# Where a vector engine sums softmax rows, and when start-up weights are requested, in a transformer block on one core

## The chip, the core and the metric

The kernel runs on one core of one Trainium2 chip. The metric is the device time of one execution in microseconds (us). The engines are named as the profile names them: PE (TensorE, matmuls; PEld is its weight load), DVE (VectorE), ACT (ScalarE), POOL (GpSimd) and SP (SyncE, here only a queue that issues DMAs). They run side by side and meet through semaphores; each works off its own instructions strictly in order.

## The reference

128 sequences of 128 tokens with 256 features go through one block: quantised self-attention, quantised cross-attention on a context, and a gated feed-forward network, each behind a layer norm and with a residual.

```
h1 = ln(x);            x = attn(h1, h1, ..., 1) + x
h2 = ln(x);            x = attn(h2, context, ..., 2) + x
a, g = split(ln(x) @ ff_w1 + ff_b1);  x = a * gelu(g) @ ff_w2 + ff_b2 + x

attn: q, k, v from 256x256 weights, 16 heads of 16 features
      sim  = fq(q) @ fq(k).T * 16**-0.5          # fq: rounded to 8 bits
      attn = softmax(sim)                        # exp, row sum, division
      out  = fq(attn) @ fq(v), then @ wo + bo
```

## The kernel before

**Tiling.** Four sequences (512 tokens) form a group; there are 32 groups. The program is a software pipeline of iterations -1 to 34. In iteration i the first attention works on group i, the second on group i-1, the feed-forward network on group i-2 (its last product and the store on i-3), and q1, k1, v1 of group i+1 are made ahead. Iterations 3 to 30 are one hardware loop, the others are written out. An iteration has 16 steps.

**Halves.** In each step one half (8 heads of one sequence) goes through softmax: steps 0 to 7 belong to the first attention, 8 to 15 to the second. For half t the work is: scores on PE (L531, into one of two PSUM buffers S), row maximum on DVE (L775) and its scaling, called shift (L782), 8 exponentials on ACT (L614, into one of two buffers ex), row sums (part of them by ACT's accumulator, the rest by DVE, L799: `ACT_SUMS`, 2 of 2 parts by ACT in steps 0 to 3 and 15, 1 in steps 8, 9, 10, 12, 13, 14), the reciprocal on DVE (L807), the normalisation to 8 bits on POOL (L984, 8 instructions, here called norm t), a DMA transpose from pn to pt issued by SP, and the product with v on PE (L547, here pv t). The reciprocal stands alone behind a wait that two halves earlier POOL has finished. The exponentials of half t wait for norm t-2, since they write over its ex; the scores of half t wait for the exponentials of half t-2.

**Jobs.** Beside the half, each step has jobs of a table, `JOBS`. Each job's product lies in one of three PSUM banks L (taken in turn), and the job three places further down the table waits for its evacuation. Around the change:

```
step 8:  up 0, up 1, ln1T 0, ln1T 1     step 12: up 4, up 5, k1 0
step 9:  wo1 2, up 2, up 3              step 13: k1 1, up 6
step 10: q1 0, q1 1                     step 14: up 7, v1 0, wo2 0
step 11: wo1 3, gate 4 to gate 7        step 15: v1 1, wo2 1, down 0
```

ln1T (ctxT, ln2T, ln3T) are transposes on PE (L442), evacuated twice: ACT copies a high part (L629), and DVE, behind it, makes the low part (L832). q and k are evacuated by ACT (L639) and cast by DVE a step later (L819, L821, L822); gate by ACT (gelu, L642, which needs another function table than the exponentials); up by DVE (L872); v by DVE (L842 or L845) with two casts behind it (L852); wo1, wo2 and down by DVE (L860, L866, L877).

**Orders written out by hand.** PE in step t: in even steps the scores of t+1; the first jobs; in even steps the scores of t+2; the other jobs; pv t-2. ACT in step t: exponentials of t, in two parts, with the high parts of transposes between them only where a transpose is the step's first job; the product o of three steps before; the evacuations; the layer norms. DVE in step t (`body`): row sum and reciprocal of half t-1; layer norm statistics; evacuations put off from the step before (wo2, down); row maximum of t+1; the first one or two evacuations in some steps; shift of t+1; casts of the step before's q and k; the remaining evacuations. POOL in step t: norm t-1, then the layer norm's rstd chain (L995 to L1000) in steps 1, 4 and 5, and residuals with bias in steps 4, 12 and 15 (L1003; xr in step 15).

**Start.** ACT's queue issues 18 small parameter loads, the last of them ff_b1, laid out one number to a packet. SP's queue issues four 256 KB weights into ex, the first x, both halves of ff_w1, four further weights, ff_w2, and, from the first iteration, x again as xr. DVE waits for all 18 parameter loads (`par_in`), releases PE's products of weights with layer norm offsets (L412, L422), takes the statistics of x, scales and splits the four first weights into two parts (L721 to L732, `split_first`), and then enters the iterations. PE waits for the whole split (`w_split`) before it transposes x in step 8 of iteration -1. ff_w1 and the second four weights are first read by PE in steps 0 to 2 of iteration 0 (L412, from 61.72 us on).

Of the kernel before, what the change touches and what calls it, by code (L numbers as in the profile page):

```python
# [63 lines left out]
    [("up", 7), ("v1", 0), ("wo2", 0)],  # L64
    [("v1", 1), ("wo2", 1), ("down", 0)],
]
FIRST_FULL = 3
NL = 3
SLOT = {job: n for n, job in enumerate(job for step in JOBS for job in step)}
# [85 lines left out]
def build(nc, a, out):  # L155
    ctx = ExitStack()
    with ctx:
# [97 lines left out]
        def of_group(view, g):  # L255
            if isinstance(g, int):
                return view[g]
            return view[bass.ds(g, 1)].rearrange("o s b d -> (o s) b d")
# [6 lines left out]
        def run(eng, body):  # L265

            for i in range(-1, FIRST_FULL):
                body(Iteration(i, i))
# [68 lines left out]
        @block.sync  # L337
        def _(sp):

            sp.sem_inc(out_done, 16)  # L340

            def load_proj(n):

                for j, k in enumerate(PROJ[n]):
                    sp.dma_start(stage[n][:, j * C * D:(j + 1) * C * D].rearrange("p (c n) -> p c n", c=C),
                                 a[w_dram[k]].rearrange("(c p) n -> p c n", p=P)).then_inc(w_in[n], 16)

            load_proj(0)
            sp.dma_start(xin[:, :, :], of_group(x_v, 0)).then_inc(x_in, 16)
            for c in range(C):  # L350
                sp.dma_start(stage[2 + c], a["ff_w1"][c * P:(c + 1) * P, :]).then_inc(w_in[2], 16)
            load_proj(1)

            sp.dma_start(W2[:, :, :], a["ff_w2"].rearrange("(f p) n -> p f n", p=P)).then_inc(w2_in, 16)

            def store(it, g, s):

                wait_emptied(sp, it.earlier() if s == 0 else it, "down", 2 * s)
                sp.sem_inc(sp_waited, 1)
                wait_emptied(sp, it, "down", 2 * s + 1)  # L360
                sp.sem_inc(sp_waited, 1)
                sp.dma_start(of_group(out_v, g)[:, 2 * s:2 * s + 2, :], xb3[:, 2 * s:2 * s + 2, :]).then_inc(out_done, 16)

            def turn(it, t):
                n, r = it.duo(t), t % 2

                sp.wait_ge(norm_done, n + 1)
                sp.sem_inc(sp_waited, 1)
                wait(sp, pv_done, n - 1)
                sp.sem_inc(sp_waited, 1)  # L370
                sp.dma_start_transpose(pt[:, r, :, :], pn[:, r, :].bitcast(F16)).then_inc(pt_in[r], 16)

            def body(it):
                i = it.i
                for t in range(STEPS):
                    b, bt = it.back(t - 2)
                    if b.has_duo(bt):
                        turn(b, bt)
                    if t == 1 and it.has(1) and it.has(0):

                        wait(sp, job_done, it.job("ctxT", 1) + 1 if it.has(-1) else it.jobs_before())
                        sp.sem_inc(sp_waited, 1)
                        sp.dma_start(xin[:, :, :], of_group(x_v, i + 1)).then_inc(x_in, 16)
                    if t == 3 and it.has(-3):
                        store(it, i - 3, 0)
                    if t == 8 and it.has(-3):
                        store(it, i - 3, 1)
                    if t == 10 and it.has(0):

                        wait(sp, job_done, it.job("ln1T", 1) + 1 if it.has(1) else it.job("ctxT", 1) + 1)  # L390
                        sp.sem_inc(sp_waited, 1)
                        sp.dma_start(xin[:, :, :], of_group(ctx_v, i)).then_inc(ctx_in, 16)
                    if t == 13 and it.has(1):

                        if it.has(0):
                            wait_emptied(sp, it, "wo1", 3)
                            sp.sem_inc(sp_waited, 1)
                            wait_emptied(sp, it, "wo1", 2)
                        sp.sem_inc(sp_waited, 1)
                        sp.dma_start(xr[:, :, :], of_group(x_v, i + 1)).then_inc(xr_in, 16)  # L400

            run(sp, body)
            sp.wait_ge(out_done, NG * 2 * 16 + 16)
# [3 lines left out]
        def _(pe):  # L407
# [143 lines left out]

            def body(it):
                if it.like == -1:
                    pe.wait_ge(w_split, 1)
                if it.like == 1:
                    pe.wait_ge(w_split, 2)
                if it.like == 2:
                    pe.wait_ge(w2_in, 16)
                for t in range(STEPS):

                    f, ft = it.ahead(t + 1)
                    if t % 2 == 0 and f.has_duo(ft):
                        scores(f, ft)
                    b, bt = it.back(t - 2)
                    jobs = it.step_jobs(t)

                    head = 0 if t % 2 == 0 and jobs and jobs[0][0][:2] == "wo" else 1
                    for j in jobs[:head]:
                        job(it, *j)

                    tail = 3 if jobs and jobs[0][0].endswith("T") else 2
                    for j in jobs[head:tail]:
                        job(it, *j)
                    f, ft = it.ahead(t + 2)
                    if t % 2 == 0 and f.has_duo(ft):
                        scores(f, ft)
                    for j in jobs[tail:]:
                        job(it, *j)
                    if it.like == 0 and t < 3:
                        raw_products(it, t)  # L580
                    if it.like == 0 and t == 3:
                        pe.wait_ge(raw_read, 1)
                    if b.has_duo(bt):
                        pv(b, bt)

# [98 lines left out]
        def _(dve):  # L684
            done = [0]

            def chain(ins):

                ins.then_inc(const_done, 1)
                done[0] += 1  # L690
                dve.wait_ge(const_done, done[0])
# [44 lines left out]
            def split_first():  # L736

                dve.wait_ge(raw_done, 1)
                chain(dve.tensor_scalar(v1_bias[:, :], L[1][:, 0:D], inv_delta[:, 2:3], None, ALU.mult))
                for j in range(2):  # L740
                    chain(dve.tensor_scalar(qk_bias[:, j, :], L[0][:, j * C:(j + 1) * C], inv_delta[:, j:j + 1], None, ALU.mult))
                for j in range(4):
                    last = split_proj(0, j)
                last.then_inc(w_split, 1)
# [49 lines left out]
            def row_sum(it, t):  # L794
                n, r = it.duo(t), t % 2
                dve.wait_ge(exp_done, (n + 1) * 2)
                m = 8 - 4 * ACT_SUMS[t]
                if m:
                    dve.tensor_reduce(total[:, r, 0:m], heads(ex[:, r, 0:m * P]), AX.X, ALU.add).then_inc(total_done, 1)  # L799

            def sum_inverse(it, t):
                n, r = it.duo(t), t % 2
                if ACT_SUMS[t] < 2:
                    dve.wait_ge(total_done, total_count(it, t))

                wait(dve, norm_done, n - 1)
                dve.reciprocal(inv_total[:, r, :], total[:, r, :]).then_inc(inv_done, 1)  # L807

            def cast(it, kind, arg):

# [122 lines left out]
            def body(it):  # L933
                for t in range(STEPS):
                    b1, t1 = it.back(t - 1)
                    if b1.has_duo(t1):
                        row_sum(b1, t1)
                        sum_inverse(b1, t1)
                    layer_norms(b1, t1)
                    for j in b1.step_jobs(t1):  # L940
                        if late(b1, t1, *j):
                            job(b1, *j)

                    f, ft = it.ahead(t + 1)
                    if f.has_duo(ft):
                        row_max(f, ft)
                    jobs = [j for j in it.step_jobs(t) if not late(it, t, *j)]
                    turns = 2 if jobs and jobs[0][0].endswith("T") else 0
                    if t % 2 and jobs and jobs[0][0] == "wo1":
                        turns = 1  # L950
                    for j in jobs[:turns]:
                        job(it, *j)
                    if f.has_duo(ft):
                        max_shift(f, ft)
                    for kind, arg in b1.step_jobs(t1):
                        if kind in ("q1", "k1", "q2", "k2"):
                            cast(b1, kind, arg)
                    for j in jobs[turns:]:
                        job(it, *j)

            dve.wait_ge(x_in, 16)
# [94 lines left out]
```

## Time and profile before

| | us |
|---|---|
| median of 3 runs | 2942.2 (2940.13 to 2952.57) |
| the profiled execution | 2950.93 |
| its span | 2949.1 |
| PE busy | 2598.0 (88%) |
| POOL busy | 2274.4 (77%) |
| ACT busy | 2200.0 (75%) |
| DVE busy | 2125.0 (72%) |
| chain that ended last | POOL 33%, PE 31%, ACT 14%, issue 10%, DVE 6%, DMA 6% |

The span runs from the first to the last instruction of the program in one profiled execution; all durations of the sections below are from that one. A matmul's end is modelled, so back-to-back matmuls overlap in the records. In the timelines a row is one instruction, or several alike merged (x8); the bracket is the engine's idle time before it and what ended that. "Idle <-issue" is time in which the engine's queue waited for nothing that the profile shows.

### The profile page before, as it was taken

How to read it: one execution, taken by the hardware profiler on the slowest of the kernel's cores; microseconds unless marked ns; L12 is line 12 of the kernel's file. 1: busy time of each engine (PE TensorE's matmuls, PEld its weight loads, DVE VectorE, ACT ScalarE, POOL GpSimd, SP SyncE). 2: the span in 40 equal slices, each digit the busy share in tenths (PEclk: the TensorE clock that was granted, in tenths of full speed). 3: DMA queues.
4: the chain of work that ended last, by engine and by line, in shares of the span. 5: the costliest groups of instructions: out<-in, count | busy, mean ns of one | idle time of the engine just before them, and what ended most of it. 6: DMA issues, size and time to landing. Idle time of an engine off the chain costs nothing.

```text
span 2949.1 us, 65783 instructions
## 1 busy us (share of the span) xinstructions
PE 2598.0 (88%) x16476; PEld 1941.7 (66%) x16476; DVE 2125.0 (72%) x4384; ACT 2200.0 (75%) x8062; POOL 2274.4 (77%) x4582
## 2 busy tenths in 40 slices
PE   4578899999999999999999989999999899999888
PEld 3446666666666666666666666666666666666666
DVE  3776777777777777777777777778777777777652
ACT  2477877777787877778787778877777878777752
POOL 1697887877788887778788778888777888777841
PEclk9679999999999999999999999999999999999999
DMA  3243333333333333333333333333333323333311
GB/s 106 51 80 62 80 72 69 76 79 72 68 79 70 74 72 78 67 75 74 67 77 78 72 72 75 72 72 72 79 73 70 78 61 81 72 75 69 65 33 29
DMA packets 617875, 209.88 MB, mean 71 GB/s; under 512 B 548304, under 2 KB 617296, under 8 KB 617296
## 3 DMA queue, kind: packets, MB, share of 16 engines
q1 hardware_dynamic: 612272, 206.65, 32.0%
q14 instruction: 301, 2.47, 0.3%
q10 hardware_dynamic: 5280, 0.41, 0.2%
q8 instruction: 22, 0.36, 0.0%
HBM read 55.99 MB, written 16.78 MB: 25 GB/s over the span
## 4 chain that ended last, share of the span: by engine, by line
POOL 33%; PE 31%; ACT 14%; issue 10%; DVE 6%; DMA 6%; POOLq 0%; ACTq 0%; DVEq 0%; SPq 0%
POOL pn L984 28%; PE L L450 18%; ACT ex L614 8%; PE L L471 7%; DMA pt<-pn 5%; ACT L614 3%; DVE total L799 3%; PE L L442 2%; POOL xr L1003 2%; POOL rstd L998 2%; PE O L547 1%; PE S L531 1%; ACT hq_hi L629 1%; ACT h L649 1%; DVE bn L903 1%
## 5 line engine op out<-in xcount | busy, mean ns | idle before, releaser
L984 POOL TENSOR_SCALAR pn<-ex,inv_total,inv_delta 128x128 uint8<-128x128 f32 x4096 | 1882.7, 478 | 518.2 <-DVE inv_total L807 508.3
L614 ACT ACTIVATE ex<-S,shift 128x128 f32<-128x128 f32 x4096 | 1310.7, 397 | 369.7 <-POOL pn L984 345.2
L775 DVE TENSOR_REDUCE negmax<-S 128x8 f32<-128x1024 f32 x512 | 621.9, 1215 | 243.8 <-PE S L531 242.8
L614 ACT ACTIVATION_READ_ACCUMULATOR ex<-S,shift 128x1 f32 x2432 | 571.8, 235 | 18.6 <-issue 18.6
L471 PE MATMUL L<-w,y 128*128 128x256 f32 x2048 | 485.7, 392 | 3.4 <-DVE xb L877 1.7
L450 PE MATMUL L<-hf_hi,w_hi 128*128 128x512 f32 x1024 | 436.3, 426 | 4.8 <-ACT gelu L642 3.9
L471 PEld LDWEIGHTS L<-w,y 128*128 128x128 f32 x2048 | 398.7, 199 | 60.1 <-DVE xb L877 3.1
L450 PE MATMUL L<-hf_lo,w_hi 128*128 128x512 f32 x1024 | 406.2, 397 | 0.0
L450 PE MATMUL L<-hf_hi,w_lo 128*128 128x512 f32 x1024 | 405.3, 396 | 0.0
L799 DVE TENSOR_REDUCE total<-ex 128x4 f32<-128x512 f32 (+1 forms) x352 | 273.4, 777 | 81.0 <-ACT ex L614 80.9
L531 PE MATMUL S<-km,qb 32*128 32x256 bf16 x2048 | 205.0, 277 | 137.3 <-ACT ex L614 112.0
L547 PE MATMUL O<-pt,vp 128*32 128x128 f16 x4096 | 214.4, 225 | 110.3 <-DMA pt<-pn 106.4
L547 PEld LDWEIGHTS O<-pt,vp 128*32 128x32 bf16 x4096 | 123.5, 97 | 268.5 <-issue 126.3
L471 PE MATMUL L<-wo,o 128*128 128x256 f32 x1024 | 283.3, 400 | 0.6 <-ACT o L621 0.6
L872 DVE SCALAR_TENSOR_TENSOR y<-L,ff_bias,gelu 128x512 f32<-128x512 f32 x256 | 185.7, 744 | 87.5 <-PE L L450 87.1
L450 PEld LDWEIGHTS L<-hf_hi,w_hi 128*128 128x128 f32 x1024 | 193.6, 189 | 72.3 <-issue 20.3
L639 ACT ACTIVATE q<-L,qk_bias 128x512 int8<-128x512 f32 x192 | 132.0, 714 | 131.7 <-PE L L450 131.7
L642 ACT ACTIVATE gelu<-L,ff_bias 128x512 f32<-128x512 f32 x256 | 168.2, 687 | 82.8 <-PE L L450 82.1
L450 PEld LDWEIGHTS L<-hf_hi,w_lo 128*128 128x128 f32 x1024 | 193.1, 189 | 47.4
L531 PEld LDWEIGHTS S<-km,qb 32*128 32x128 bf16 x2048 | 59.1, 92 | 250.2 <-ACT ex L614 162.3
L450 PEld LDWEIGHTS L<-hf_lo,w_hi 128*128 128x128 f32 x1024 | 193.8, 189 | 39.8
L471 PEld LDWEIGHTS L<-wo,o 128*128 128x128 f32 x1024 | 182.4, 192 | 38.1 <-issue 8.0
(106 smaller groups left out, 4207.4 us busy)
## 6 DMA issues: line engine op xcount, KB each, us to landing
xin<-in_x SPq DMA_DIRECT2D x32, 512.0 KB, 3.6
xr<-in_x SPq DMA_DIRECT2D x32, 512.0 KB, 3.5
xin<-in_ctx SPq DMA_DIRECT2D x32, 512.0 KB, 3.5
out<-xb SPq DMA_DIRECT2D x64, 256.0 KB, 2.2
pt<-pn SPq DMA_TRANSPOSE x512, 3.0
y<-in_ff_w SPq DMA_DIRECT2D x2, 1024.0 KB, 9.8
w<-in_ff_w SPq DMA_DIRECT2D x1, 1024.0 KB, 18.0
ex<-in_a_wq SPq DMA_DIRECT2D x1, 256.0 KB, 3.8
```

The lines of the kernel that those rows point to most:

```text
L442: last = pe.transpose(L[it.bank(kind, c)][:, s * P:(s + 1) * P], src[:, s, c * P:(c + 1) * P], ident_f[:, :])
L450: last = pe.matmul(dst, w(x, c), h(y, c), start=n == 0, stop=n == 3 * blocks - 1)
L471: last = pe.matmul(dst, h(c), w(c), start=c == 0, stop=c == blocks - 1)
L531: last = pe.matmul(S[:, p, c * 256:(c + 1) * 256].rearrange("p (h k) -> p h k", h=2), qb[att][rows, c, s * P:(s + 1) * P], km[att][rows, c ...
L547: last = pe.matmul(O[32 * p:32 * p + 32, c * P:(c + 1) * P], vp[att][:, s, par, 4 * c + p, :], pt[:, r, 4 * q + 2 * c + par, :], start=par ...
L614: last = act.activation(ex[:, r, h * P:(h + 1) * P], S[:, 2 * r + q, (h % 4) * P:(h % 4 + 1) * P], ACT.Exp, bias=shift[:, r, h:h + 1], sca ...
L639: act.activation(q8[:, st, k % 2, :], L[bank][:, :], ACT.Identity, bias=bias).then_inc(emptied[bank], 1)
L642: act.activation(gelu[:, arg % 4, :], L[bank][:, :], ACT.Gelu, bias=ff_bias[:, FB + arg:FB + arg + 1]).then_inc(emptied[bank], 1)
L775: dve.tensor_reduce(negmax[:, r, :], heads(S[:, 2 * r:2 * r + 2, :].rearrange("p a n -> p (a n)")), AX.X, ALU.max, negate=True).then_inc(m ...
L799: dve.tensor_reduce(total[:, r, 0:m], heads(ex[:, r, 0:m * P]), AX.X, ALU.add).then_inc(total_done, 1)
L872: dve.scalar_tensor_tensor(out=y[:, arg, :], in0=L[bank][:, :], scalar=ff_bias[:, arg:arg + 1], in1=gelu[:, arg % 4, :], op0=ALU.add, op1= ...
L984: last = pool.tensor_scalar(low[:, h, :, 0], ex[:, r, h * P:(h + 1) * P], inv_total[:, r, h:h + 1], inv_delta[:, 4 * att + 3:4 * att + 4], ...
```

## The change

The row sum and the reciprocal of half t are issued by DVE within step t instead of at the head of step t+1, for three steps and only where the step's first job is not a transpose: in step 8 in front of the low part of ln1T 0, in step 14 in front of the evacuation of v1 0, in step 15 (reciprocal alone, since ACT makes all its sums) in front of the evacuation of v1 1. In iteration 1 step 8 begins with a transpose, so nothing moves there; step 8's move stands in iterations 2 to 30, 29 of them. SP waits for all 18 parameter loads before it issues ff_w1 and everything behind it. PE may transpose x in iteration -1 as soon as DVE has read the offset products (a first count on `raw_read`), and waits for the split weights only in step 9; the later wait on `raw_read` counts one more.

```diff
--- before.py
+++ after.py
@@ -64,6 +64,7 @@
     [("up", 7), ("v1", 0), ("wo2", 0)],
     [("v1", 1), ("wo2", 1), ("down", 0)],
 ]
+SUM_BEFORE = {8: "ln1T", 14: "v1", 15: "v1"}
 FIRST_FULL = 3
 NL = 3
 SLOT = {job: n for n, job in enumerate(job for step in JOBS for job in step)}
@@ -347,6 +348,7 @@
 
             load_proj(0)
             sp.dma_start(xin[:, :, :], of_group(x_v, 0)).then_inc(x_in, 16)
+            sp.wait_ge(par_in, 16 * 18)
             for c in range(C):
                 sp.dma_start(stage[2 + c], a["ff_w1"][c * P:(c + 1) * P, :]).then_inc(w_in[2], 16)
             load_proj(1)
@@ -551,12 +553,14 @@
 
             def body(it):
                 if it.like == -1:
-                    pe.wait_ge(w_split, 1)
+                    pe.wait_ge(raw_read, 1)
                 if it.like == 1:
                     pe.wait_ge(w_split, 2)
                 if it.like == 2:
                     pe.wait_ge(w2_in, 16)
                 for t in range(STEPS):
+                    if it.like == -1 and t == 9:
+                        pe.wait_ge(w_split, 1)
 
                     f, ft = it.ahead(t + 1)
                     if t % 2 == 0 and f.has_duo(ft):
@@ -579,7 +583,7 @@
                     if it.like == 0 and t < 3:
                         raw_products(it, t)
                     if it.like == 0 and t == 3:
-                        pe.wait_ge(raw_read, 1)
+                        pe.wait_ge(raw_read, 2)
                     if b.has_duo(bt):
                         pv(b, bt)
 
@@ -739,6 +743,7 @@
                 chain(dve.tensor_scalar(v1_bias[:, :], L[1][:, 0:D], inv_delta[:, 2:3], None, ALU.mult))
                 for j in range(2):
                     chain(dve.tensor_scalar(qk_bias[:, j, :], L[0][:, j * C:(j + 1) * C], inv_delta[:, j:j + 1], None, ALU.mult))
+                dve.sem_inc(raw_read, 1)
                 for j in range(4):
                     last = split_proj(0, j)
                 last.then_inc(w_split, 1)
@@ -806,6 +811,11 @@
                 wait(dve, norm_done, n - 1)
                 dve.reciprocal(inv_total[:, r, :], total[:, r, :]).then_inc(inv_done, 1)
 
+            def sums_within(it, t):
+
+                jobs = it.step_jobs(t)
+                return it.has_duo(t) and any(k == SUM_BEFORE.get(t) for k, _ in jobs) and not jobs[0][0].endswith("T")
+
             def cast(it, kind, arg):
 
                 st = int(kind[1]) - 1
@@ -933,7 +943,7 @@
             def body(it):
                 for t in range(STEPS):
                     b1, t1 = it.back(t - 1)
-                    if b1.has_duo(t1):
+                    if b1.has_duo(t1) and not sums_within(b1, t1):
                         row_sum(b1, t1)
                         sum_inverse(b1, t1)
                     layer_norms(b1, t1)
@@ -955,7 +965,10 @@
                     for kind, arg in b1.step_jobs(t1):
                         if kind in ("q1", "k1", "q2", "k2"):
                             cast(b1, kind, arg)
-                    for j in jobs[turns:]:
+                    for n, j in enumerate(jobs[turns:]):
+                        if sums_within(it, t) and j == (SUM_BEFORE[t], jobs[-1][1] if t == 15 else 0):
+                            row_sum(it, t)
+                            sum_inverse(it, t)
                         job(it, *j)
 
             dve.wait_ge(x_in, 16)
```

## Rows read from the trace of the kernel before

**Rows 1.** Timeline of PE, scores of step 10: start, duration, work, idle.

```profile
259.95 0.39 PE L531 MATMUL S<-km,qb 32*128 32x256 bf16 x4 [0.96 <-ACT ex L614]
...
2694.41 0.39 PE L531 MATMUL S<-km,qb 32*128 32x256 bf16 x4 [0.95 <-ACT ex L614]
```

**Rows 2.** Timeline of DVE, 1462 to 1487 us (steps 8 to 11).

```profile
1468.88 1.29 DVE L832 TENSOR_TENSOR hq_lo<-L,hq_hi 128x512 fp32r<-128x512 f32 x2 [1.75 <-ACT hq_hi L629]
1470.08 0.68 DVE L799 TENSOR_REDUCE total<-ex 128x4 f32<-128x512 f32 x1
...
1472.56 1.40 DVE L872 SCALAR_TENSOR_TENSOR y<-L,ff_bias,gelu 128x512 f32<-128x512 f32 x2
1473.88 0.68 DVE L799 TENSOR_REDUCE total<-ex 128x4 f32<-128x512 f32 x1
```

**Rows 3.** Timeline of ACT in the same stretch.

```profile
1464.63 1.40 ACT L614 ACTIVATE ex<-S,shift 128x128 f32<-128x128 f32 x5
...
1474.86 1.40 ACT L614 ACTIVATE ex<-S,shift 128x128 f32<-128x128 f32 x5 [3.10 <-POOL pn L984]
...
1478.65 2.25 ACT L614 ACTIVATE ex<-S,shift 128x128 f32<-128x128 f32 x8
...
1482.21 1.27 ACT L642 ACTIVATE gelu<-L,ff_bias 128x512 f32<-128x512 f32 x2
```

**Rows 4.** Timeline of POOL in the same stretch.

```profile
1471.28 3.48 POOL L984 TENSOR_SCALAR pn<-ex,inv_total,inv_delta 128x128 uint8<-128x128 f32 x8 [7.81 <-DVE inv_total L807]
```

**Rows 5.** Timeline of PE in the same stretch.

```profile
1472.45 0.39 PE L450 MATMUL L<-hf_hi,w_lo 128*128 128x512 f32 x1
...
1477.45 0.39 PE L531 MATMUL S<-km,qb 32*128 32x256 bf16 x4 [0.95 <-ACT ex L614]
1478.04 0.41 PE L547 MATMUL O<-pt,vp 128*32 128x128 f16 x8 [0.19 <-DMA pt<-pn]
...
1483.55 0.40 PE L450 MATMUL L<-hf_hi,w_hi 128*128 128x512 f32 x1
```

**Rows 6.** Timeline of DVE, 1412 to 1425 us (steps 14, 15 and 0).

```profile
1417.18 0.78 DVE L852 CAST vp<-v 128x256 bf16<-128x256 int8 x2
1420.26 0.20 DVE L807 RECIPROCAL inv_total<-total 128x8 f32<-128x8 f32 x1 [2.31 <-issue]
...
1423.75 0.20 DVE L807 RECIPROCAL inv_total<-total 128x8 f32<-128x8 f32 x1
```

**Rows 7.** Timeline of POOL, 1394 to 1425 us.

```profile
1414.96 3.66 POOL L984 TENSOR_SCALAR pn<-ex,inv_total,inv_delta 128x128 uint8<-128x128 f32 x8 [1.46 <-DVE inv_total L807]
...
1420.93 4.33 POOL L984 TENSOR_SCALAR pn<-ex,inv_total,inv_delta 128x128 uint8<-128x128 f32 x10
```

**Rows 8.** Busy time: PE, PEld, DVE, ACT, POOL; granted clock; DMA.

```profile
1438.00:1443.00 5.00, 5.00 (x21) 4.23 (x21) 4.81 (x15) 4.84 (x20) 4.76 (x12) 0.66 0.30 57
```

**Rows 9.** DMA queues, 0:9, 9:13 and 24:25 us: packets, MB, share.

```profile
q10 hardware_dynamic: 1662, 0.01, 10.2%
...
q10 hardware_dynamic: 220, 0.00, 3.3%
...
q10 hardware_dynamic: 454, 0.00, 26.0%
```

**Rows 10.** Timeline of DVE, 26 to 46 us.

```profile
27.01 0.29 DVE L705 COPY h<-ln_b 128x256 f32<-128x256 f32 x1 [21.38 <-DMA ff_bias<-in_ff_b]
...
33.91 2.79 DVE L721 TENSOR_SCALAR ex<-ex,row_scale 128x256 f32<-128x256 f32 x2
...
37.81 0.61 DVE L721 TENSOR_SCALAR ex<-ex,row_scale 128x256 f32<-128x256 f32 x2
```

**Rows 11.** Timeline of PE in the same stretch.

```profile
41.82 1.94 PE L442 MATMUL L<-ident_f,xin 128*128 128x128 f32 x8 [8.97 <-DVE wo L732]
45.33 0.77 PE L450 MATMUL L<-hq_hi,q_hi 128*128 128x512 f32 x1 [1.57 <-DVE hq_lo L832]
```

**Rows 12.** Timeline of POOL, 30 to 40 us.

```profile
33.94 2.35 POOL L1003 TENSOR_TENSOR xr<-xr,bias_row 128x1024 f32<-128x1024 f32 x1
```

## The prediction

> **What bounds the kernel now.** I read the page's chain first: POOL and PE share it almost evenly, so no engine bounds alone, and only an edit that shortens a place where the chain changes engines can pay. Then I went through one iteration, about 87 us, engine by engine. In step 10 PE has finished q1 1 at 1476.50, stands 0.95 us until the exponentials of half 10 are done, and 0.19 us more for the transposed half 8 [rows 5]. The same wait stands in each of the 29 iterations 2 to 30 [rows 1]. Backwards: the exponentials of half 10 started at 1474.86 after 3.10 us of waiting for norm 8 [rows 3]; norm 8 started at 1471.28 after 7.81 us without an inverse [rows 4]; and DVE summed half 8 only at 1470.08, behind both low parts of ln1T [rows 2], though its exponentials, started at 1464.63, were through at about 1467.2 (those of half 10 took 2.6 us, 1474.86 to 1477.45 [rows 3, 5]). That is the delay which the first part of the change attacks. PE had 0.95 + 0.19 = 1.14 us to win there.
>
> **Step 8.** Removed from the head of step 9 and put in front of the low parts: one row sum (0.68) and one reciprocal (0.20), 0.91 with the gap between them. DVE stood idle for 1.75 us before the first low part, until 1468.88 [rows 2], so they run from about 1467.2 to 1468.1 in that hole; were it gone, they would put 0.9 on the low parts, for which q1 waits. Norm 8 started 0.3 behind its reciprocal; it now starts at 1468.4 instead of 1471.28 and ends at 1471.9 (3.48 long [rows 4]). What is late next for the exponentials of half 10 is shift 10, which stands behind a row maximum and an evacuation on DVE and ended at about 1472.65, just before the up evacuations [rows 2]; with 0.9 less ahead of it, 1471.75. So they start at 1471.9, 2.9 earlier, and end at 1474.5, before q1 1 does. SP issues transpose 8 2.9 earlier too (its ctx load, queued in step 10 behind it, likewise), and pv 8, which came 3.3 behind norm 8's end, could start at 1475.2. Both waits of PE go: 1.14.
>
> Not all of it arrives. Gate 7 starts at 1483.55 [rows 5] and writes the bank of gate 4, which ACT's gelu empties from 1482.21 to 1482.9 [rows 3]. With PE 1.14 earlier gate 7 would be due at 1482.4. That gelu follows a table load and the exponentials of half 11, and these, at 1478.65 [rows 3], start on the end of norm 9, whose sum DVE began at 1473.88 behind the two evacuations of up [rows 2]. The first of them moves up by 0.9, the second can't start before PE's last matmul of up 3, started at 1472.45, is out at 1472.84 [rows 5]: sum 9 comes at 1473.5, 0.35 earlier, and the gelu ends at 1482.55. Gate 7 then starts at 1482.6, 0.95 earlier. The bounds: 0.6 if norm 9 doesn't move, 1.14 if the bank never matters. I take 0.95, as each term of it stands in rows; behind gate 7 its gelu, the table load, the exponentials of half 12 and k1 follow as one chain. 29 x 0.95 = 27.6 us (17.4 to 33).
>
> **Steps 14 and 15.** Norm 14 waits 1.46 us for its inverse [rows 7], since sum 14 stands behind v1 0's evacuation and its two casts; put ahead of them, it frees norm 14 at most 1.46 earlier, by my estimate 1.3, as a norm starts 0.15 or more behind the one before. Reciprocal 15 stands behind the loop's branch, where DVE idles 2.31 us for its instructions and starts at 1420.26 [rows 6]; it comes about 3.5 earlier. But POOL only passes this on as far as inverse 0: norm 15 starts at 1420.93 and norm 0 right behind it at 1424.4 [rows 7], while inverse 0 is there at 1423.95 [rows 6] and norms start 0.23 to 0.3 behind an inverse. Of 1.3 us, 0.15 is left. Against it: v1 0's evacuation comes 0.9 later (who waits is wo2 1, three jobs on, behind another product), and v1 1's 0.2 to 0.3 later, since reciprocal 15 waits for exponentials that end about when DVE gets there; the branch, wo2 1, down 0, row maximum 1 and inverse 0 are queued behind that, while 0.20 goes from behind the branch. Net 0, from -0.3 to +0.15 an iteration.
>
> The two casts of v1 0 now run beside norm 14. Those of v1 1 did: they took 0.78 and the norm 3.66 where norm 8 took 3.48 [rows 4, 6, 7], so about 0.2 of slack goes, of 1.15 at hand. The Trainium skill (Advanced Engine Details and Errata, VectorE Performance Modes) is harsher: DVE's two-port operations and POOL's instructions block each other. By that both pairs of casts would lengthen POOL's chain in full (rival e).
>
> **The start.** DVE waits 21.38 us, until 27.01, for the parameters [rows 10]. Their queue had 1,662 packets through by 9 us, then 220 in the 4 us in which ff_w1's rows went beside it, but 454 in one us when the other queue ran dry [rows 9]. With SP silent after x, 3,618 of the page's 5,280 packets are left at 9 us; at 454 a us that is 8.0, plus 0.4 for landing: 17.4, 9.6 earlier. Bounds: 3.5 (only the 4 us at 55 a us go), and 11.4 if the queue takes over all 624 packets that both moved in that us [rows 9]. I take 9.6, nearest to the row without rivals.
>
> Then the split. PE's transposes began at 41.82 when it was over, and q1 at 45.33 [rows 11]; with the transposes and ACT's copies done during the split, only the two low parts (1.29 [rows 2]) stand between: 2.2 saved. Also, xr's bias sum on POOL ran from 33.94 for 2.35 [rows 12], and beside it DVE's first pair of scalings took 2.79 instead of 0.61 [rows 10]. xr is now requested last, 4.5 MB behind the parameters, and lands when the split is over: 2.2 more. I take 4.4 (2.2 to 4.4). The start gives 14.0 (5.7 to 15.8).
>
> Late weights cost nothing: they and xr were in by 33.94, so within 30.5 us of the request; from 17.4 that is 47.9 at worst, and PE reads ff_w1 first at 61.72, less 14, 47.7. The Trainium skill (DMA: Bandwidth & Descriptors, Rules for kernel authors) advises the opposite of this edit, to issue a DMA early and wait late. By that rule the start would gain nothing from the late request.
>
> **The sum.** 27.6 + 0 + 14.0 = 41.6 us. The profiled execution took 2950.9 (span 2949.1), 8.7 above the median of the runs shown. From it 2909.3 follows; set against the median of 2942.2, 2900.6. 0.5% of this kernel, about what a measurement can tell from no change, is 14.7 us.
>
> **The rivals.** (a) *The bank decides, or the parameters stay slow*: norm 9 doesn't move (17.4), or the start gives only 5.7 + 2.2. For it: ACT's queue in the start may be bound by itself, as the row of 454 still had company. The first gives 2911, the second 2907, both 2917. 0.16.
>
> (b) *More comes through*: PE keeps all 1.14, POOL's 0.15 too, the start 15.8. 29 x 1.29 + 15.8 = 53: 2889. Less half-clock time (see d) would add to it. 0.12.
>
> (c) *The loop gives it back*: pv 1 starts on POOL's norms 14, 15, 0, 1 in a row; if DVE's later way over the branch delays inverse 0 as much as PE has gained, only the start is left: 2942.2 - 14 = 2928. Against it: that needs 0.95, the moved work is 0.3. 0.12.
>
> (d) *Slower, by the clock*: in the stretch 1438 to 1443, behind PE's longest idle time, the granted clock was 0.66 on average, between its levels of 1.2 and 2.4 GHz [rows 8]; 5 x 0.34 = 1.7 us of matmul time lost, there in front of slack. With another period it may fall elsewhere. Should it fall in every iteration on steps 8 to 13, where PE has next to no slack, it costs 29 x 1.7 = 49: slower by 8 us, 2950, or 2958 with the start at its lower 5.7. It decides from 41.6 / 29 = 1.43 us an iteration. Against it: PE will idle less in these steps than before. 0.06.
>
> (e) *Casts and norms shut each other out*: 0.78 for v1 1's casts and about as much for v1 0's, 1.5, against 1.15 of slack: 0.35 an iteration, 10 us, 2911. Against it: the norm beside the casts grew by 0.18 only [rows 4, 7]. It is what the Trainium skill's rule above would make of the moved casts. 0.04.
>
> **How the numbers follow.** The forecast itself has 0.50. The range takes in (a) with both misses, (e), most of (b), and the clock's share either way (an estimate: a quarter of the 49 us of (d), 12): 2884 to 2924; outside lie (c) and (d), 0.18. Faster by over 0.5% (below 2927.5): 0.50 + 0.16 + 0.12 + 0.04 + a third of (c), 0.86. Slower by over 0.5%: half of (d) and a little, 0.03. Within: 0.11.
>
> **What would show it.** Right: reciprocal 8 within 1.2 us of the end of its exponentials; no PE wait in front of scores 12 and pv 8; gate 7 about 1 us earlier and the period down from 87.0 to 86.0; norm 14 without a wait, norm 0 waiting for inverse 0; the first DVE operation behind the parameters near 17.4, and q1 near 31.4. Wrong: a wait of the low parts or of q1 behind the sum; PE idle before gate 7 that eats the gain; a wait for pv 1 that has grown beyond its 2.3 us; parameters landing after 22; half clock in each iteration.

## The result, and the profile after

The changed kernel takes 2898.64 us (median of 4 runs, 2891.36 to 2902.22) against 2941.9: a ratio of 0.985, 95% interval 0.9838 to 0.9861. That is 43.3 us less; 41.6 were forecast, from 2942.2 to 2901. The profiled execution, whose rows stand below, took 2897.67 us with a span of 2895.9. The profiled executions of before, `e2_start` and `e3_14_15` took 8 to 9 us more than the medians of their kernels, those of the other kernels with several runs at most 2.7, so that a difference between two traces is not that between two medians: it is 53.2 us here. Of these 53.2, 15.4 lie ahead of the exponentials of half 8 in iteration 2, 34.2 in the 29 iterations behind them, and 3.6 behind those.

**Step 8.** The iteration shown starts its exponentials of half 8 at 1433.46, the one shown of before at 1464.63 [rows 3]. DVE, ACT, POOL and PE in steps 8 to 11, each from its timeline:

```profile
1436.03 0.69 DVE L804 TENSOR_REDUCE total<-ex 128x4 f32<-128x512 f32 x1
1436.75 0.20 DVE L812 RECIPROCAL inv_total<-total 128x8 f32<-128x8 f32 x1
1437.70 1.29 DVE L842 TENSOR_TENSOR hq_lo<-L,hq_hi 128x512 fp32r<-128x512 f32 x2 [0.74 <-ACT hq_hi L633]
...
1441.80 0.75 DVE L882 SCALAR_TENSOR_TENSOR y<-L,ff_bias,gelu 128x512 f32<-128x512 f32 x1 [0.44 <-PE L L452]
1442.46 0.68 DVE L804 TENSOR_REDUCE total<-ex 128x4 f32<-128x512 f32 x1
```

```profile
1433.46 1.40 ACT L618 ACTIVATE ex<-S,shift 128x128 f32<-128x128 f32 x5
...
1440.79 1.40 ACT L618 ACTIVATE ex<-S,shift 128x128 f32<-128x128 f32 x5 [0.21 <-DVE shift L787]
...
1447.16 2.17 ACT L618 ACTIVATE ex<-S,shift 128x128 f32<-128x128 f32 x8 [1.11 <-POOL pn L997]
...
1450.64 1.84 ACT L646 ACTIVATE gelu<-L,ff_bias 128x512 f32<-128x512 f32 x3
```

```profile
1437.24 3.45 POOL L997 TENSOR_SCALAR pn<-ex,inv_total,inv_delta 128x128 uint8<-128x128 f32 x8 [4.36 <-DVE inv_total L812]
```

```profile
1445.26 0.39 PE L533 MATMUL S<-km,qb 32*128 32x256 bf16 x4
1445.59 0.41 PE L549 MATMUL O<-pt,vp 128*32 128x128 f16 x8
...
1451.39 0.50 PE L452 MATMUL L<-hf_hi,w_hi 128*128 128x512 f32 x1
...
1452.98 0.41 PE L549 MATMUL O<-pt,vp 128*32 128x128 f16 x8
```

The sum runs at 1436.03, 2.57 us behind the start of its exponentials (it was 5.45 [rows 2, 3]), in the hole ahead of the low parts, which keep 0.74 us of it and begin 4.24 us into the iteration, as before (4.25). Norm 8 is 2.87 us earlier. The exponentials of half 10 now wait 0.21 us, and for the shift, as foreseen. PE has no idle time before scores 12 and pv 8, where it had 0.95 and 0.19 [rows 5]. The evacuation of up 3 waits for PE, sum 9 is 0.25 earlier in the iteration, and gelu 4, the first of three from 1450.64, holds gate 7 until 1451.39: that is 0.99 earlier in the iteration than before, behind 0.14 us without a matmul, and the first of them takes 0.1 longer; so pv 9, at 1452.98, stands 19.52 us behind the iteration's start where it stood 20.41. 0.89 us an iteration come out of step 11; 0.95 were forecast. The mean period of the 29 iterations fell from 86.96 to 85.78, below the 86.0 foretold.

**Steps 14, 15 and the loop's branch**, in the same iteration, DVE and POOL:

```profile
1467.74 0.67 DVE L804 TENSOR_REDUCE total<-ex 128x4 f32<-128x512 f32 x1
...
1471.80 0.20 DVE L812 RECIPROCAL inv_total<-total 128x8 f32<-128x8 f32 x1
...
1472.73 2.51 DVE L862 CAST vp<-v 128x256 bf16<-128x256 int8 x2
1475.82 0.42 DVE L876 TENSOR_TENSOR x<-L,xb 128x256 f32<-128x256 f32 x1 [0.58 <-issue]
```

```profile
1468.94 3.61 POOL L997 TENSOR_SCALAR pn<-ex,inv_total,inv_delta 128x128 uint8<-128x128 f32 x8 [0.17 <-issue]
1472.52 2.35 POOL L1016 TENSOR_TENSOR xr<-xr,bias_row 128x1024 f32<-128x1024 f32 x1
1474.85 3.63 POOL L997 TENSOR_SCALAR pn<-ex,inv_total,inv_delta 128x128 uint8<-128x128 f32 x8
1479.61 1.73 POOL L997 TENSOR_SCALAR pn<-ex,inv_total,inv_delta 128x128 uint8<-128x128 f32 x4 [1.13 <-DVE inv_total L812]
```

Norm 14 has lost its wait of 1.46 [rows 7], and norm 0 (1479.61) has won one: 1.13 us for inverse 0. So POOL's lead is handed over to that wait, as forecast, except that 0.15 of it was to be left. What was not: the casts of v1 1 took 2.51 us instead of 0.78 [rows 6], because POOL's bias sum (1472.52 for 2.35), which used to start only when they were done (1418.59, while DVE stood at the branch), now runs beside them. It shows as DVE's busy time on the page: 2195.9 us, against 2142.4 in `e4_step8_start`, the same kernel without the moves of steps 14 and 15, with as many instructions. PE's wait for pv 1 has not grown: it is 2.1 us in the mean of the iterations without a stretch at 1.2 GHz, and was 2.3.

**The start**, DVE, PE and POOL, and ACT's DMA queue from 10 to 12 and from 14 to 16 us (packets, MB, share):

```profile
17.13 0.29 DVE L709 COPY h<-ln_b 128x256 f32<-128x256 f32 x1 [11.50 <-DMA ff_bias<-in_ff_b]
...
24.15 0.61 DVE L725 TENSOR_SCALAR ex<-ex,row_scale 128x256 f32<-128x256 f32 x2
```

```profile
26.34 1.94 PE L444 MATMUL L<-ident_f,xin 128*128 128x128 f32 x8 [3.38 <-ACT xin L653]
31.12 0.77 PE L452 MATMUL L<-hq_hi,q_hi 128*128 128x512 f32 x1 [2.83 <-DVE hq_lo L842]
```

```profile
32.15 2.38 POOL L1016 TENSOR_TENSOR xr<-xr,bias_row 128x1024 f32<-128x1024 f32 x1 [8.06 <-DMA xr<-in_x]
```

```profile
q10 hardware_dynamic: 402, 0.00, 10.0%
...
q10 hardware_dynamic: 1823, 0.27, 106.7%
```

The parameters are in at 17.13 instead of 27.01 [rows 10], the first scalings take 0.61 instead of 2.79, and q1 starts at 31.12 instead of 45.33 [rows 11]: 14.2 us. The first norm is at 46.74 instead of 61.57.

**The clock.** Busy time in the stretch behind pv 1, in three iterations in a row of the kernel before, then in four of the changed one (the figure behind POOL's is the granted clock, 1 for 2.4 GHz, 0.5 for 1.2):

```profile
1263.00:1269.00 6.00, 5.75 (x32) 4.70 (x33) 5.79 (x18) 4.90 (x20) 5.76 (x14) 0.72 0.37 87
1351.00:1357.00 6.00, 6.00 (x46) 4.71 (x43) 5.64 (x17) 5.23 (x23) 5.69 (x14) 1.00 0.35 71
1437.00:1443.00 6.00, 5.73 (x32) 4.65 (x33) 5.79 (x18) 4.84 (x20) 5.76 (x14) 0.72 0.36 86
```

```profile
1064.00:1070.00 6.00, 6.00 (x26) 4.80 (x26) 5.81 (x18) 5.65 (x24) 5.47 (x14) 0.72 0.45 85
1150.00:1156.00 6.00, 6.00 (x31) 5.06 (x28) 5.79 (x18) 5.12 (x21) 5.69 (x14) 0.72 0.36 72
1237.00:1243.00 6.00, 6.00 (x40) 4.80 (x39) 5.81 (x17) 5.76 (x26) 5.47 (x13) 1.00 0.46 87
1322.00:1328.00 6.00, 6.00 (x43) 4.69 (x44) 5.80 (x19) 5.17 (x22) 5.60 (x14) 1.00 0.37 72
```

Before, every second iteration had a stretch at 1.2 GHz here, 14 of the 29 from step 8 of iteration 2 to step 8 of iteration 31; after, 8 of 29. Worked out from the starts of the exponentials of half 8, an iteration without such a stretch ("clean" below) took 86.56 us before and 85.47 after, one with it 87.38 and 86.56.

### The profile page after: what moved, and what is told of

It is laid out like the page before. It is cut to its first block, busy times and chain, and to the rows that moved or that the text cites. A ratio compares the mean times of both kernels' runs of the same rounds, so it can differ in the third digit from the quotient of the medians.

```text
span 2895.9 us, 65784 instructions
## 1 busy us (share of the span) xinstructions
PE 2588.4 (89%) x16476; PEld 1926.7 (67%) x16476; DVE 2195.9 (76%) x4384; ACT 2200.2 (76%) x8062; POOL 2262.5 (78%) x4582
## 4 chain that ended last, share of the span: by engine, by line
POOL 28%; PE 27%; ACT 19%; issue 15%; DVE 9%; DMA 2%; DVEq 0%; ACTq 0%; POOLq 0%; SPq 0%
POOL pn L997 25%; PE L L452 15%; ACT ex L618 12%; PE L L473 6%; PE L L444 3%; DVE total L804 2%; ACT L618 2%; POOL rstd L1011 2%; DMA pt<-pn 2%; ACT hq_hi L633 2%; PE S L533 1%; PE O L549 1%; DVE hq_lo L842 1%; ACT gelu L646 1%; DVE bn L913 1%
## 5 line engine op out<-in xcount | busy, mean ns | idle before, releaser
L618 ACT ACTIVATION_READ_ACCUMULATOR ex<-S,shift 128x1 f32 x2432 | 565.8, 233 | 45.9 <-issue 45.9
L473 PE MATMUL L<-w,y 128*128 128x256 f32 x2048 | 474.7, 386 | 3.4 <-DVE xb L887 1.7
L473 PEld LDWEIGHTS L<-w,y 128*128 128x128 f32 x2048 | 390.1, 194 | 57.1 <-DVE xb L887 3.1
L787 DVE TENSOR_SCALAR shift<-negmax,score_scale 128x8 f32<-128x8 f32 x512 | 197.4, 386 | 11.7
```

The source lines that it names most:

```text
L473: last = pe.matmul(dst, h(c), w(c), start=c == 0, stop=c == blocks - 1)
L618: last = act.activation(ex[:, r, h * P:(h + 1) * P], S[:, 2 * r + q, (h % 4) * P:(h % 4 + 1) * P], ACT.Exp, bias=shift[:, r, h:h + 1], sca ...
L787: dve.tensor_scalar(shift[:, r, :], negmax[:, r, :], score_scale[:, t // 8:t // 8 + 1], None, ALU.mult).then_inc(shift_done, 1)
```

## The experiments

Each kernel is the changed one with the edit shown, or the kernel before with one part of the change. The columns below are worked out from each trace: the start of the exponentials of half 8 in iteration 2; the 29 iterations behind it; of these, how many have a stretch at 1.2 GHz; and the mean of one iteration without it.

```
                     time, ratio to before (95%)        to it. 2   29 it.  1.2 GHz  clean
before               2942                                 247.1   2521.7     14    86.56
changed              2898.6  0.985  (0.9838, 0.9861)      231.7   2487.5      8    85.47
e1_step8             2908.8  0.9892 (0.9877, 0.9907)      248.9   2482.4      5    85.44
e2_start             2926.6  0.9944 (0.9931, 0.9958)      234.6   2521.2     14    86.56
e3_14_15             2944.9  1.0011 (1.0002, 1.002)       247.5   2528.4     17    86.70
e4_step8_start       2893.2  0.9837 (0.9824, 0.9851)      232.3   2481.7      4    85.45
e9_steps_8_9         2889.8  0.9822 (0.9809, 0.9835)      234.7   2476.1     11    85.01
e7_sum_twice         2900.1  0.9855 (0.984,  0.987)       233.3   2487.7      8    85.54
e10_15, e11_14       2930.6 each, one run                235.0, 233.5   2516.6, 2514.8   13, 12   86.37, 86.32
e5_load_wait         2935.5, one run, another chip       234.6   2518.8     13    86.49
e6_pe_early          2945.8, one run, another chip       245.6   2521.1     14    86.43
e8_xr_early          2916.9, one run, another chip       237.0   2497.7     14    85.75
```

The kernel before took 2937.7 us in its one run on that other chip. What lies behind the 29 iterations took 175.6 to 180.5 us, in step with how much of it ran at 1.2 GHz (13.7 to 23.9 us), in kernels with and without each part of the change. A single run, which is also a profiled one, therefore settles a row, and not a few microseconds of the whole.

**Step 8 alone** (`e1_step8`): `SUM_BEFORE = {8: "ln1T"}`, the edits of the start undone.

> The kernel before with the sum and reciprocal of half 8 moved, nothing else. My theory (PE in step 10 gains 0.95 us and the exponentials of half 12 come 0.9 us earlier, 29 times): 26 to 28 us faster than before, about 2915; norm 8 about 2.9 us earlier, PE with no idle time before the scores of half 12, period down by about 0.9. Rival (the loop gives it back unless steps 14 and 15 clear POOL's way too): under 8 us faster, with a longer wait for pv 1.

33.8 us faster, more than expected, and against the rival. The clean iteration fell by 1.12, which is 32.5 us in 29. Between the two traces these iterations differ by 39.3; the other 6.8 are the clock's: 14 iterations with a stretch at 1.2 GHz took 0.82 us longer each in the kernel before, 5 of them 0.95 longer here.

**The start alone** (`e2_start`): `SUM_BEFORE = {}`.

> The kernel before with the two edits of the start alone (SP's wait, PE's earlier transposes). My theory: the first norm at 46.7 instead of 61.6 and the whole of these 14.8 us kept to the end, about 2927. Rival (the late weights hold the first iterations back, or the half clock of the first 250 us takes it back): the exponentials of half 8 in iteration 2 less than 12 us earlier than 247.1. Period unchanged at 86.96.

16.0 us faster; first norm at 47.67, iteration 2 at 234.6, 12.5 earlier, which is just the theory's side of the line, and an unchanged iteration. The late weights hold nothing back. The way to iteration 2 varies by itself: `e1_step8`, whose start is that of before, got there at 248.9, and of these ways 109 to 119 us run at 1.2 GHz.

**Steps 14 and 15 alone** (`e3_14_15`): `SUM_BEFORE = {14: "v1", 15: "v1"}`, the start undone.

> The kernel before with the moves of steps 14 and 15 alone. My theory: norm 14 1.3 us earlier without any wait, norm 0 unmoved, since inverse 0 comes when it came; no change of the time, within 5 us of 2942. Rival (POOL's chain from norm 14 to norm 1 bounds the loop): 1.3 x 30 = 39 us faster. Rival (DVE comes later over the loop's branch and puts it on inverse 0): 3 to 9 us slower.

2.4 us slower, an interval just above 1. POOL's chain doesn't bound: norm 14 comes 1.32 us earlier and norm 0 0.14 later. Scores 2 and inverse 0 come 0.20 later.

**Without steps 14 and 15** (`e4_step8_start`): `SUM_BEFORE = {8: "ln1T"}`.

> The changed kernel without the moves of steps 14 and 15. My theory: the sum of the step 8 and start parts, 41 to 43 us faster than before, the same as the changed kernel within 4 us (2897 to 2902). If steps 14 and 15 carry a part of the change's gain, it is slower than the changed kernel by that part; if they cost what the later evacuations cost, it is 3 to 6 us faster than the changed kernel.

2893.2, 49.3 faster than before and 5.4 less than the changed kernel, though the two intervals overlap. The two parts measured alone, 33.8 and 16.0, add up to 49.8. Steps 14 and 15 carry no part of the gain. Their clean iterations differ by 0.02 only; the 5.8 us between their 29 iterations are mainly the clock's, 8 against 4.

**One of the two** (`e10_15` with `{15: "v1"}`, `e11_14` with `{14: "v1"}`, both with the start).

> The changed kernel with the move of step 15 alone (and the start). My theory (this move costs: reciprocal 15 waits for its exponentials, and the loop's branch comes later on DVE): scores 2 and inverse 0 0.1 to 0.2 us later than in the kernel before, norm 14 unmoved, loop period without half clock 86.7 instead of 86.56. Rival (step 14's later evacuation of v1 0 costs): nothing moves here.

> The changed kernel with the move of step 14 alone (and the start). My theory: norm 14 1.3 us earlier, everything from half 0 on unmoved, period without half clock 86.56. Rival: 86.7, with inverse 0 0.2 us later.

My theory of which move costs missed. Step 15 alone leaves scores 2 and inverse 0 within 0.01 us; step 14 alone puts them 0.07 later; both together (e3) 0.20. The clean iterations, 86.37 and 86.32 and not 86.7, are even shorter than before, but this difference comes up in steps 2 to 5, behind all of the moved work. In the means of the clean iterations the wait that I named is there: in `e10_15` the evacuation of v1 1 comes 0.22 us later, and so does DVE's first instruction behind the branch; but the reciprocal, 0.20, is no longer queued behind it. With step 14 alone the evacuation is on time and DVE's first instruction behind the branch 0.08 late. With both the evacuation is 0.28 late and DVE 0.40, less the 0.20 of the reciprocal. DVE in step 15 of `e10_15`, then of `e11_14`:

```profile
1488.98 0.20 DVE L812 RECIPROCAL inv_total<-total 128x8 f32<-128x8 f32 x1
...
1489.91 0.50 DVE L862 CAST vp<-v 128x256 bf16<-128x256 int8 x2
1493.09 0.42 DVE L876 TENSOR_TENSOR x<-L,xb 128x256 f32<-128x256 f32 x1 [2.69 <-PE L L473]
```

```profile
1488.53 2.73 DVE L862 CAST vp<-v 128x256 bf16<-128x256 int8 x2
1491.91 0.20 DVE L812 RECIPROCAL inv_total<-total 128x8 f32<-128x8 f32 x1 [0.65 <-issue]
```

With step 15 alone POOL is not early, the casts take 0.50, and DVE stands 2.69 us at the branch (the row names PE, but the product evacuated there was out over 4 us before). With step 14 alone the casts take 2.73 beside the bias sum, but DVE then stands only 0.65: its queue, presumably, has gone over the branch meanwhile. From the start of v1 1's evacuation to DVE's first instruction behind the branch it is 3.88 us with short casts, before and in `e10_15`, and 3.97 and 4.00 with long ones, in `e11_14` and `e3_14_15`. Of the 2 us by which the casts grow, about 0.1 arrives.

**The sum doubled** (`e7_sum_twice`): ahead of the moved sum of half 8,

```diff
+                            if t == 8:
+                                dve.wait_ge(exp_done, (it.duo(t) + 1) * 2)
+                                dve.tensor_reduce(spare[:, 0:4], heads(ex[:, 0, 0:4 * P]), AX.X, ALU.add)
                             row_sum(it, t)
```

> The changed kernel with a second row sum of half 8 (0.68 us, into a tile that nobody reads) ahead of the real one. My theory (the moved sum lies in DVE's 1.75 us hole ahead of the low parts, and norm 8 may come up to about 1 us later before PE sees it): norm 8 0.7 us later, low parts, gate 7 and period unmoved, time within 3 us of 2898.6. Rival (each part of a us of norm 8 counts, or the low parts come later): 0.7 x 29 = 20 us slower.

```profile
1436.98 0.69 DVE L973 TENSOR_REDUCE spare<-ex 128x4 f32<-128x512 f32 x1
1437.58 0.68 DVE L805 TENSOR_REDUCE total<-ex 128x4 f32<-128x512 f32 x1
...
1438.65 1.29 DVE L843 TENSOR_TENSOR hq_lo<-L,hq_hi 128x512 fp32r<-128x512 f32 x2 [0.15 <-ACT hq_hi L634]
```

The low parts still wait 0.15 us for ACT, norm 8 comes 0.59 later than in the changed kernel, and pv 9 stands at 19.52 us of the iteration in both. 2900.1 against 2898.6: the hole covers the sum, even two, and PE doesn't see norm 8's last half microsecond.

**Sum 9 moved too** (`e9_steps_8_9`):

```diff
-SUM_BEFORE = {8: "ln1T", 14: "v1", 15: "v1"}
+SUM_BEFORE = {8: "ln1T", 9: "up"}
-... j == (SUM_BEFORE[t], jobs[-1][1] if t == 15 else 0):
+... j == (SUM_BEFORE[t], {15: jobs[-1][1], 9: 3}.get(t, 0)):
```

> The start edits and step 8's move, none of steps 14 and 15, and a new one: the sum and reciprocal of half 9 in step 9 in front of the evacuation of up 3. My theory (PE's idle 0.14 us before gate 7, which I read as the wait for gelu 4 behind norm 9, is all that is left of step 8's saving): norm 9 about 1 us earlier, no idle time before gate 7, the exponentials of half 12 at 21.4 instead of 21.63 us behind those of half 8, 4 to 7 us faster than the kernel with the same start and step 8 alone (2893), about 2888. Rival (gate 7 waits for something else, or the later evacuation of up 3 is waited for): same time as 2893 or slower.

```profile
1435.90 0.67 DVE L804 TENSOR_REDUCE total<-ex 128x4 f32<-128x512 f32 x1
...
1436.79 0.75 DVE L882 SCALAR_TENSOR_TENSOR y<-L,ff_bias,gelu 128x512 f32<-128x512 f32 x1
...
1437.04 5.16 POOL L997 TENSOR_SCALAR pn<-ex,inv_total,inv_delta 128x128 uint8<-128x128 f32 x12 [1.73 <-DVE inv_total L812]
```

Norm 9 is 1.19 us earlier in its iteration, PE's gap before gate 7 is gone, and the exponentials of half 12 start 21.23 us in: 0.40 less, more than the 0.23 expected. 2889.8 us is the lowest of all, 3.4 below `e4_step8_start`, less than expected and with intervals that overlap; clear of the noise it is only against the changed kernel. By the clean iteration (0.44 x 29 = 12.8) it should have been more; 11 iterations with a stretch at the lower clock against 4 took 7 us of it.

**The start's parts** (one run each, on the other chip): `e5_load_wait` has SP's wait alone, `e6_pe_early` PE's earlier transposes alone, both with sums as before; `e8_xr_early` is the changed kernel with xr's first load in front of SP's wait:

```diff
+            sp.dma_start(xr[:, :, :], of_group(x_v, 0)).then_inc(xr_in, 16)
             sp.wait_ge(par_in, 16 * 18)
...
-                    if t == 13 and it.has(1):
+                    if t == 13 and it.has(1) and it.like >= 0:
```

> Of the start edits SP's wait alone; sums as before. My theory: the parameters land at 17.1 instead of 26.7, DVE's first scaling is no longer held (0.6 instead of 2.79 us) since xr comes late, so the split ends 12 us earlier, at 29.7; first norm at about 49.3. Rival (POOL's bias sum is not what held the scaling): the split ends 9.9 us earlier and the scaling takes 2.8.

> Of the start edits PE's early transposes alone; sums as before, no wait on SP. My theory: the transposes run beside the split, q1 starts right behind the two low parts, 2.2 us earlier, first norm at 59.4. Rival (something else bounds q1): less than 1 us.

> The changed kernel with the first xr load put back to the front, ahead of SP's wait. My theory: POOL's bias sum runs beside DVE's first scaling again, which takes 2.8 instead of 0.6 us, and the parameters land 0.5 to 1.5 us later for sharing with 0.5 MB more; first norm 2.5 to 3.7 us later than 46.74. Rival (the long scaling was not POOL's doing): only the later landing shows, first norm under 1.5 us later.

q1 of the first two, then parameters, scaling and q1 of the third with POOL's bias sum:

```profile
33.34 0.77 PE L452 MATMUL L<-hq_hi,q_hi 128*128 128x512 f32 x1 [1.57 <-DVE hq_lo L838]
```

```profile
28.35 0.29 DVE L708 COPY h<-ln_b 128x256 f32<-128x256 f32 x1 [22.72 <-DMA ff_bias<-in_ff_b]
...
44.39 0.77 PE L451 MATMUL L<-hq_hi,q_hi 128*128 128x512 f32 x1 [4.87 <-DVE hq_lo L841]
```

```profile
18.12 0.29 DVE L710 COPY h<-ln_b 128x256 f32<-128x256 f32 x1 [12.50 <-DMA ff_bias<-in_ff_b]
...
25.13 2.67 DVE L726 TENSOR_SCALAR ex<-ex,row_scale 128x256 f32<-128x256 f32 x2
...
34.15 0.77 PE L453 MATMUL L<-hq_hi,q_hi 128*128 128x512 f32 x1 [4.87 <-DVE hq_lo L843]
...
25.04 2.35 POOL L1017 TENSOR_TENSOR xr<-xr,bias_row 128x1024 f32<-128x1024 f32 x1
```

With the wait alone q1 comes 45.33 - 33.34 = 11.99 us earlier, of which 9.82 are the landing (17.19); the other 2.17 are the scaling that is no longer held. With the transposes alone q1 stands 16.04 behind the landing, which came at 28.35 in that run, against 18.32 before: 2.28. Its first norm was at 60.41, not at 59.4, for that later landing. With xr early the scaling is held again (2.67), q1 stands 16.03 behind the landing instead of 13.99: 2.04. The first norm of `e5_load_wait` was at 49.51, for 49.3 expected. That of `e8_xr_early`, at 50.80, is 4.06 later than the changed kernel's, 0.4 us beyond my bound. 3.03 of the 4.06 are there at q1. The rest lies in q1: its matmuls of 512 columns follow each other at 0.43 us for the first 6 in the changed kernel and for the first 11 in `e8_xr_early` and in `e2_start`, and at 0.23 from there on, with a granted clock of 1.00 in all of these stretches. With 6 to 11 such matmuls the first norms of the kernels with one and the same start lie between 46.74 and 47.87.

`e8_xr_early` took 2916.9 us, 18.2 more than the median of the changed kernel, of which the start explains 4 to 5. Between the two traces 5.3 us lie ahead of iteration 2, 10.2 in the 29 iterations and 3.7 behind them. The loop is the same code; its clean iteration is 0.28 longer, nearly all of it from steps 2 to 5, and 14 iterations instead of 8 have a stretch at 1.2 GHz. What sets this is not shown. Against the 2937.7 of that chip's kernel before, `e5_load_wait` was 2.2 us faster and `e6_pe_early` 8.1 slower, so the 12 and 2 us that their rows show at q1 are not seen in single runs of the whole; `e2_start`, with both, shows them.

## Why the prediction was right, and where not

**The number is nearer than its terms.** 41.6 us were forecast and 43.3 measured. By parts, step 8 gave 33.8 for 27.6 (`e1_step8`), the start 16.0 for 14.0 (`e2_start`), and the kernel with the moves of steps 14 and 15 took 5.4 more than the one without, for 0. That the three deviations nearly cancel is luck. About 5 of the 5.4 are the clock's between the two traces.

**Step 8: right, with the term a little too large and its follow-up too small.** The chain of the forecast (sum in the hole, norm 8, shift 10, no wait of PE, the bank of gate 4) shows row by row, `e7` confirms the cover and `e9` the bank. 0.89 us were measured at exponentials 12 for 0.95. But the clean iteration became 1.09 shorter, not 0.89: 0.1 to 0.2 us more come up between steps 2 and 5. Kernels without this move differ from before by 0.08 and 0.14 (`e5`, `e6`) and by about 0.2 (`e10`, `e11`) in the same steps, and `e8` differs from the changed kernel by 0.28 with the same loop, so I don't claim this for the move; it stays open. The wait for pv 1, by which rival (c) would have taken the gain back, did not grow.

**Steps 14 and 15: net zero, right; a collision beside it was sized too small.** The forecast looked for the loss in the wait of reciprocal 15 for its exponentials, 0.2 to 0.3, against the 0.20 that leaves the queue behind the branch: `e10` shows 0.22 and 0.20. The collision of casts and POOL, which I had sized by the 0.18 us that a norm grows beside casts, is 1.7 us per iteration with the bias sum, and costs about 0.1 only because the branch's idle time takes it in. Rival (e) had the collision, but with the wrong partner and the wrong bearer of the cost: beside the bias sum it is DVE's cast that is held, not POOL.

The Trainium skill (Advanced Engine Details and Errata, VectorE Performance Modes) says that GpSimd's instructions and DVE's two-port ones block each other. The traces agree, instruction by instruction. The bias sum is one instruction of 2.35 us, and the first of the two casts beside it takes 2.31, where it took 0.29 alone (`e10`). A norm is eight instructions of about 0.45, and in the kernel before the first cast beside it takes 0.57 and the norm's seventh instruction 0.62. Whether the two inputs of the bias sum matter, or only its length, no run tells.

**The start: 14.0 forecast, 14.2 at q1.** The landing came at 17.13 for 17.4, but not as I had summed it: I took 454 packets a us throughout. By 9 us 1,970 packets were through instead of 1,662. From 10 to 12 us the queue moved 402 in two, and from 14 to 16 it moved 1,823, ff_b1's among them. My rate was twice too high for the one stretch and half of the other; the errors cancelled, which is luck. The upper bound of 11.4 is a slip too: at 624 packets a us the same sum gives 11.8. Beside ff_w1's rows, from 9 to 13 us in the kernel before, ACT's queue had moved 220 packets [rows 9], and SP's as many:

```profile
q1 hardware_dynamic: 221, 1.64, 99.2%
```

The Trainium skill (DMA: Bandwidth & Descriptors, Queues, rings and completion order) says that each DMA engine takes turns between queues packet by packet. The trace agrees. The Trainium skill's rule (DMA: Bandwidth & Descriptors, Rules for kernel authors) to issue a DMA early, weighed against this edit in the forecast, did not hold for weights that share the engines with what is waited for: `e5`, with nothing but the later request, has the parameters 9.8 us earlier. `e5` and `e8` also show the other term, the scaling held by the bias sum: 0.61 us with xr late, 2.67 with xr early.

**The clock: priced as a spread, and it was a gain.** The forecast gave rival (d) a loss and the range 12 us either way. In the 29 iterations of the profiled executions 14 stretches at 0.82 us each became 8 at 1.09, which is 2.8 us less; behind them 17.1 us ran at 1.2 GHz instead of 23.9, and that part is 3.6 us shorter. The four runs of the changed kernel took 2891.4 with a mean granted clock of 0.975, 2897.7 with 0.973, and 2899.6 and 2902.2 with 0.972. What sets in which iteration PE's clock falls is not shown. The number goes along with the length of the iteration only loosely: 14 in both kernels of 86.56 us, 8 in the changed one (85.47) and in `e7` (85.54), 4 and 5 at 85.45 and 85.44, 11 at 85.01, but 14 again in `e8` (85.75).

## What to carry to other kernels

An operation that hands work to another engine belongs in the first hole behind its input, in front of evacuations that wait for somebody else anyway; look for the engine's idle time there and for who is idle at the other end. Follow the gain to the next shared buffer and to the next engine's order: of 2.9 us at norm 8, PE could use 1.1, a bank let through 0.9, and of the 1.3 us at norm 14 nothing arrived. Many tiny packets that are waited for should not share the DMA engines with long rows that nobody needs yet: here that was 9.8 us.

## What the runs showed that I had not expected

A cast from int8 to bf16 on DVE beside POOL's bias sum takes 2.3 to 2.5 us instead of 0.3, and costs the loop only about 0.1, as DVE would otherwise stand 2.3 to 2.7 us at the loop's branch. A share of the time of any change to this loop is the clock's: 4 to 17 of 29 iterations with a stretch at 1.2 GHz, 0.8 to 1.1 us each, so that two kernels 0.02 us apart in a clean iteration lay 5.8 us apart over 29. Even the clean iteration of one and the same loop differed by 0.28 us between two executions.
